# A graph attention kernel on 8 cores: two code paths in one block, and the last addition on GpSimd

### What is the reference?

```python
def layer(h, adj, W, a):                      # layer 1 takes W transposed and a as a vector
    Wh = h @ W
    e = leaky_relu((Wh @ a1)[:, None] + (Wh @ a2)[None, :], 0.2)
    attention = softmax(where(adj > 0, e, -9e15), axis=1)
    return elu(attention @ Wh)

h = maximum(layernorm(x), 0); x = x + layer(h, adj, W0, a0)
h = maximum(layernorm(x), 0); x = x + layer(h, adj, W1, a1)
return x
```

### What was edited?

The fast and the general path are put in one block, so that each engine comes to its branch when its own part of the fast path is done, after a wait for the verdict. The verdict is made between the two halves. The last addition of each half goes to GpSimd; the subtraction of 1 in it is made earlier, on the first layer's result `xs`, once on VectorE. The stores stand behind SyncE's branch.

```diff
-        stored = nc.alloc_semaphore("stored")
-        fast(nc, x, adj, w, out, fast_int, ident, wblk, stored)
-        general(nc, x, adj, out, fast_int, ident, wblk, stored)
+        result = ctx.enter_context(nc.sbuf_tensor("result", [P, NB, F], F32))
+        out_ready = nc.alloc_semaphore("out_ready")
+        decided = nc.alloc_semaphore("decided")
+        block = ctx.enter_context(nc.Block())
+        fast(nc, block, x, adj, w, fast_int, ident, wblk, result, out_ready, decided)
+        general(nc, block, x, adj, out, fast_int, ident, wblk, result, out_ready, decided)
...
# fast: SyncE
-            for h in range(2):
-                n = slice(h * HB, (h + 1) * HB)
-                sp.wait_ge(out_ready, h + 1)
-                sp.dma_start(out[:, n], ex[:, n]).then_inc(stored, 16)
...
# fast: GpSimd
+            def put_out(h):
+                n = slice(h * HB, (h + 1) * HB)
+                pool.wait_ge(rest_ready, h + 1)
+                pool.wait_ge(ex_ready, NG + 1 + h)
+                nc.gpsimd.tensor_tensor(ex[:, n], ex[:, n], sq[:, n], ALU.add).then_inc(out_ready, 1)
...
             invert(MB + NG - 1)
+            for h in range(2):
+                put_out(h)
...
# fast: VectorE
-                nc.vector.tensor_copy(fast_int[0:1], verdict[:, 3:4])
+                nc.vector.tensor_copy(fast_int[0:1], verdict[:, 3:4]).then_inc(decided, 1)
...
-                then(stt(sq[:, n], v[:, n], 0.0, xs[:, n], ALU.max, ALU.add))
-
-            def put_out(h):
-                n = slice(h * HB, (h + 1) * HB)
-                dve.wait_ge(ex_ready, NG + 1 + h)
-                stt(ex[:, n], ex[:, n], -1.0, sq[:, n], ALU.add, ALU.add).then_inc(out_ready, 1)
+                stt(sq[:, n], v[:, n], 0.0, xs[:, n], ALU.max, ALU.add).then_inc(rest_ready, 1)
...
                     centre(MB + q)
+                    if q == 0:
+
+                        then(ts(xs[:, 0:NB], xs[:, 0:NB], -1.0, None, ALU.add))
...
             finish(0)
+            decide()
             finish(1)
-            put_out(0)
-            put_out(1)
-            decide()
...
# general: all engines
         def when_needed(eng):
+            eng.wait_ge(decided, 1)
             return eng.If(eng.value_load(fast_int[0:1, 0:1], min_val=0, max_val=1) < 1)
...
# general: SyncE
                 sp.wait_ge(tile_done, len(tiles))
-                sp.dma_start(out, y[:]).then_inc(stored, 16)
-                sp.wait_ge(stored, 16)
-            sp.wait_ge(stored_fast, 32)
+            for h in range(2):
+                n = slice(h * HB, (h + 1) * HB)
+                sp.wait_ge(out_ready, h + 1)
+                sp.dma_start(out[:, n], y[:, n]).then_inc(stored, 16)
+            sp.wait_ge(stored, 32)
```

More of the change, by code:

```diff
@@ L76, in build, with fast @@
         wblk = ctx.enter_context(nc.sbuf_tensor("wblk", [2 * F, 2, 2 * (F + 2)], F32))
-        stored = nc.alloc_semaphore("stored")
-        fast(nc, x, adj, w, out, fast_int, ident, wblk, stored)
-        general(nc, x, adj, out, fast_int, ident, wblk, stored)
-def fast(nc, x, adj, w, out, fast_int, ident, wblk, stored):
+        result = ctx.enter_context(nc.sbuf_tensor("result", [P, NB, F], F32))
[4 more added lines that the diff above has]
+        general(nc, block, x, adj, out, fast_int, ident, wblk, result, out_ready, decided)
+def fast(nc, block, x, adj, w, fast_int, ident, wblk, ex, out_ready, decided):
     _, JB, F = x.shape
@@ L150, in fast @@
         xm = v
-        ex = sb("ex", [P, NB, F])
         hn = ex
@@ L254, in fast @@
         x1_ready = sem("x1_ready")
-        out_ready = sem("out_ready")
         most_ready = sem("most_ready")
         span_exp = sem("span_exp")
+        rest_ready = sem("rest_ready")
         flags_ready = sem("flags_ready")
         counted = sem("counted")
-        block = ctx.enter_context(nc.Block())
         def u32(t):
@@ L1332, in _, with general @@
             finish(0)
+            decide()
             finish(1)
-            put_out(0)
-            put_out(1)
-            decide()
-def general(nc, x, adj, out, fast_int, ident, wblk, stored_fast):
+def general(nc, block, x, adj, out, fast_int, ident, wblk, y, out_ready, decided):
     _, JB, F = x.shape
@@ L1341, in general @@
     PB = out.shape[1]
+    HB = PB // 2
     TILES = (JB, PB)
@@ L1360, in general @@
         x1 = sb("x1", [P, JB, F])
-        y = sb("y", [P, PB, F])
         hT = sb("hT", [F2, JB // 2, P])
@@ L1435, in _ @@
             with when_needed(sp):
-                sp.wait_ge(stored_fast, 32)
+                sp.wait_ge(out_ready, 2)
                 sp.dma_start(x0[:], x).then_inc(x_in, 16)
@@ L1451, in _ @@
             with when_needed(pool):
-                pool.wait_ge(stored_fast, 32)
+                pool.wait_ge(out_ready, 2)
                 nc.gpsimd.memset(mhalf[:], -0.5).then_inc(set_up, 1)
@@ L1488, in _ @@
             with when_needed(pe):
-                pe.wait_ge(stored_fast, 32)
+                pe.wait_ge(out_ready, 2)
                 for layer, t, n in tiles:
@@ L1510, in _ @@
             with when_needed(act):
-                act.wait_ge(stored_fast, 32)
+                act.wait_ge(out_ready, 2)
                 for layer, t, n in tiles:
@@ L1602, in _ @@
             with when_needed(dve):
-                dve.wait_ge(stored_fast, 32)
+                dve.wait_ge(out_ready, 2)
                 for layer, t, n in tiles:
```

### What did one profiled run look like?

How to read it: one execution, slowest core, us unless ns; L and a number is a source line. 1 busy time by engine, 2 the same in 40 slices (tenths; PEclk the granted TensorE clock), 3 DMA queues, 4 the chain that set the end, 5 groups by cost and what they waited for, 6 DMA issues and landing times.

```text
span 861.1 us, 22049 instructions; the slowest of 8 cores (853.0 to 861.1 us)
## 1 busy us (share of the span) xinstructions
PE 650.0 (75%) x9602; PEld 632.6 (73%) x9602; DVE 682.9 (79%) x933; ACT 721.2 (84%) x851; POOL 99.4 (12%) x158
## 2 busy tenths in 40 slices
PE   1488887785988589694977688985877768676893
PEld 0378787775988589694977678885877768676883
DVE  3689879959897789768987698967889697969676
ACT  0499999779787979689998999869987999588853
POOL 4321000100001000100101000010001000100110
PEclk9979999998999799988998889987989969888997
DMA  9999999999999999999999999999999999995800
GB/s 147 84 86 87 85 87 85 87 86 79 81 86 87 87 86 87 86 87 86 86 87 86 85 86 88 86 86 86 87 87 83 87 88 86 87 86 53 69 9 15
DMA packets 19252, 71.03 MB, mean 82 GB/s; under 512 B 2128, under 2 KB 2512, under 8 KB 19024
## 3 DMA queue, kind: packets, MB, share of 16 engines
q0 software_dynamic: 18432, 67.12, 93.4%
q1 hardware_dynamic: 576, 2.36, 1.0%
q10 hardware_dynamic: 144, 0.10, 0.1%
HBM read 270.63 MB, written 0.26 MB: 315 GB/s over the span
## 4 chain that ended last, share of the span: by engine, by line
ACT 36%; DVE 21%; PE 17%; DMA 13%; issue 10%; POOL 2%; ACTq 0%; DVEq 0%; SPq 0%
ACT a L545 23%; PE acc L795 12%; DMA ring<-adj 11%; DVE a L1071 5%; ACT late L580 5%; DVE a L1063 4%; ACT kept L563 3%; DVE entries L1053 2%; DMA xs<-x 2%; DVE R L1121 2%; POOL stats L429 2%; PE acc L842 1%; ACT kept L591 1%; PE S L757 1%; PE S L744 1%
## 5 line engine op out<-in xcount | busy, mean ns | idle before, releaser
L795 PE MATMUL acc<-G,a 128*128 128x130 f16 x7904 | 539.0, 230 | 104.7 <-DVE a L1071 99.4
L795 PEld LDWEIGHTS acc<-G,a 128*128 128x128 fp8e4 x7904 | 516.9, 103 | 114.2 <-DVE a L1071 101.2
L545 ACT ACTIVATE a<-srow,bigd 128x1024 uint8<-128x1024 f32 x448 | 475.3, 1142 | 26.6 <-PE acc L795 26.6
L1063 DVE TENSOR_TENSOR a<-ring,a 128x1024 uint32<-128x1024 uint32 x98 | 119.7, 1222 | 94.8 <-ACT a L545 85.2
L424 POOL DMA_DIRECT2D ring<-adj x107 | 57.3, 535 | 618.6 <-DVE a L1071 610.6
L1053 DVE TENSOR_TENSOR entries<-entries,ring 128x1024 uint32<-128x1024 uint32 x99 | 120.7, 1219 | 0.0
L1071 DVE TENSOR_TENSOR a<-ring,a 128x1024 uint32<-128x1024 uint32 x98 | 119.4, 1219 | 0.0
L817 PE MATMUL S<-late 128*128 128x130 f16 x384 | 51.1, 222 | 19.2 <-issue 19.2
L580 ACT ACTIVATE late<-srow,bigd 128x1024 uint8<-128x1024 f32 x56 | 59.5, 1138 | 0.0
L817 PEld LDWEIGHTS S<-late 128*128 128x128 fp8e4 x384 | 38.2, 100 | 20.3 <-issue 20.3
L817 PE MATMUL S<-late,kept 128*128 128x130 f16 x384 | 51.4, 224 | 0.0
(11 more groups left out here) (163 smaller groups left out, 608.5 us busy)
## 6 DMA issues: line engine op xcount, KB each, us to landing
ring<-adj POOLq DMA_DIRECT2D x107, 512.0 KB, 22.8
kept<-adj POOLq DMA_DIRECT2D x16, 512.0 KB, 59.2
late<-adj POOLq DMA_DIRECT2D x5, 512.0 KB, 94.2
xs<-x SPq DMA_DIRECT2D x1, 1792.0 KB, 15.2
xs<-x SPq DMA_DIRECT2D x1, 256.0 KB, 3.4
out<-ex SPq DMA_DIRECT2D x2, 128.0 KB, 1.8
wp<-weights ACTq DMA_DIRECT2D x1, 98.0 KB, 3.5
```

Of the source, the lines that this page charges most:

```text
L545: r = nc.scalar.activation(to[:, b], srow_of(0, g)[:, 0:rows], ACT.Relu, bias=bigd[0][:, blocks * l + b:blocks * l + b + 1], scale=BIG)
L795: r = nc.tensor.matmul(chunk(g, k), tile[:, n, b * P:(b + 1) * P].bitcast(FP8), G0[:, near_blocks * l + n, c].rearrange("p t e -> p (t e)" ...
L1063: tts(u32(to), u32(tile), u32(to), ALU.bitwise_and).then_inc(a1_ready, 1)
```

### How long did it take before?

| | |
|---|---|
| time, median of 3 (us) | 865.5 |
| the profiled execution: its own time (us) | 864.14 |
| the profiled execution: span of the slowest core (us) | 861.1 |
| spans of the 8 cores (us) | 853.0 to 861.1 |
| busy, share of the span: PE / DVE / ACT / POOL | 75% / 79% / 84% / 12% |
| DMA engines, adjacency queue | 93.4% |

### What was expected?

Adjacency loads and three engines bound most of the kernel, VectorE's chain and 5.3 us with no engine busy its end. The sum, -1.4 us with a few tenths given back, gave 864.3 us, between 862.2 and 866.3.

### Did it help?

The kernel needs nearly the same time, 0.3% less.

| | before | changed |
|---|---|---|
| time, median of 16 runs each (us) | 866.34 (864.68 to 868.79) | 863.70 (861.47 to 866.52) |
| ratio | | 0.997, 95% interval 0.996 to 0.998 |
| profiled execution: its own time / longest span (us) | 864.14 / 861.1 | 863.48 / 861.5 |
| time less longest span (us) | 3.04 in this execution; 2.9 to 3.9 in 52 further runs, median 3.48 | 1.96 to 2.12 in 16 runs, median 2.02 |

What follows compares the result with a forecast made beforehand.

Steps and rivals of the forecast that it cites:

- a few tenths given back: Mid-kernel: the new pass over the first layer's result on VectorE was to return a few tenths of the 1.4 us.
- The step that was to bring the gain: At the kernel's end: the span was to end near 859.7 instead of 861.1 us, 1.4 us earlier.
- the expected term: The -1.4 us at the end of the span, from one meeting less and two additions (0.86 us) off VectorE.
- The span's end: After the last row: GpSimd arrives at about 858.9, one meeting and the end take about 0.8 us, so near 859.7.
- one meeting: At the end, all engines met, loaded the verdict, branched and met again; one of these meetings was to go.
- Only GpSimd was to have load and branch still ahead at the end: After its addition, near 856.1, GpSimd still loads the verdict and branches, about 2.5 to 3 of the 5.3 us.
- GpSimd's addition: At the end GpSimd adds 256 columns in an estimated 0.6 us, its work ending near 856.1.
- The store lands 1.8 us after its issue: Chain beside GpSimd's at the end: the output store lands at about 858, 1.8 us after issue.
- The pass that subtracts 1: Mid-kernel, once on VectorE over the first layer's result: at most 0.69 us, much of it perhaps hidden.
- The rival: At the end GpSimd starts load and branch at 856.1, not 855.8, gaining nothing; pass exposed: about 866.5 us; no own chance.

### Why the prediction came out near the time, and where its sum was wrong

The prediction was 864.3 us: 865.5 us before, less 1.4 us read off the end of the span, with a few tenths given back. Measured were 863.7 us, 2.6 us below before (1.7 to 3.5), and 1.8 below (0.5 to 3.1) when the changed kernel ran again. Direction and range held. The step that was to bring the gain failed; that the number came out near was luck: the expected term gave nothing, and one of the same size that the prediction did not have took its place.

**Main cause of the gain.** What the runs show is that the time of an execution less its longest span became shorter, from a median of 3.48 us in 52 runs of the kernel before to 2.02 and 2.04 us in 28 runs of the changed one. It comes with putting both paths in one block: with the single block alone, the verdict last, the additions on VectorE and the stores ahead of the branch, it was 1.91 us, and 1.82 with the stores behind the branch as well; with two blocks and only the additions moved to GpSimd it stayed 3.35 us. The prediction had no term for it. Why one block makes it shorter is not settled, and that it is time behind the last instruction is itself only argued. In the traces of the three kernels with two blocks, one to four instruction fetches begin after the last instruction on each of the 24 cores, and in those of the one-block kernels none does on 34 of 40. But the time does not follow the fetches. With one block and the additions on VectorE a fetch did begin after the end on six cores, and ended 0.7 to 0.9 us after it, with 1.8 us behind the span; with two blocks and the additions on GpSimd the fetches ended 2.3 to 2.4 us after the last instruction, before 1.1 to 1.7, with no more time behind the span. So that fetches behind the end are the cause is not shown.

**The span's end: expected 1.4 us earlier, in fact unchanged.** From the final reduction of the flags to the last instruction, called the tail here, the eight cores took 13.19 us in the mean before and 13.23 after. The prediction took one meeting away (right in kind; before, 0.35 us passed from VectorE's last row to TensorE's load of the verdict) and gave GpSimd, behind its addition, 2.5 to 3 us for loading the verdict and branching. Those took 0.95 us, most of it while the addition still ran, so that GpSimd was through 0.2 us behind it. What the prediction left out was GpSimd's drain, the instruction at the end of its part of the block, which has no row in the views: 4.56 us. In the kernel before that drain was reached when GpSimd's own work ended, at about 837 us, and nobody waited for it. The single block puts it behind the wait for the verdict, and the late addition moves it on to 8.49 us after the flags' reduction, so it ends at 13.04 and the span with it. With the additions back on VectorE the drain was over at 9.4, the tail was 12.06 us and the kernel took 861.48 us, against 862.94 for the changed kernel, each beside a kernel before of 864.3 us. With the additions on GpSimd in two blocks the drain stood in front of the verdict's load and of TensorE's branch: the tail was 4.3 us longer and the kernel took 869.68 us.

**Only GpSimd was to have load and branch still ahead at the end.** Right for TensorE, not for VectorE. Before, TensorE's branch over the general body took 3.3 to 3.8 us at the very end; in the changed kernel it starts behind the verdict between the halves and is over 8.1 to 8.5 us after the flags' reduction, well ahead of the end at 13.2. VectorE comes to its branch only behind the second half, at 7.4, and to its drain at 10.5 to 11.0; only GpSimd's drain hid that, and once the additions were back with VectorE, its drain came last on three cores and ended the span there. In the kernel before no instruction fetch begins for 16 us, and then four begin 0.8 to 1.4 us behind these branches, on all eight cores, before the engines go on. The Trainium skill, "Runtime: NRT & Kernel Launch", section "Instruction fetch mechanics", says that a taken branch to a target outside the pages held forces a fetch before execution goes on; the trace agrees where the body skipped is long: 3.5 us on TensorE, while GpSimd, whose body is short, went on within 0.2 us.

**GpSimd's addition, estimated at 0.6 us, its end at 8.3 us after the flags' reduction.** It took 0.72 us, and ended at 8.27. That the end fitted so well was in part luck: ScalarE's last exponential ended at 7.4, not at 7.6, and the addition began 0.14 us behind it and took 0.1 us longer.

**The store lands 1.8 us after its issue.** It took 2.7 us now. SyncE passed its wait at 11.2 to 12.0 us, where 10.2 was expected; since the drain ends later, that cost nothing.

**The pass that subtracts 1: at most 0.69 us, partly hidden.** It took 0.42 us; with it alone the time was 1.0005 of before (0.999 to 1.002), so no cost is seen.

**The rival, that load and branch make up nearly all of the 5.3 us at the end,** was right for TensorE in the kernel before: 0.5 us load, about 0.4 of register work and check and a 3.5 us branch. But it wanted GpSimd to be held by them, and GpSimd was held by its drain. As the rival said, the span ended no earlier; its 866.5 us was wrong, since it too had no term behind the span, and counted the pass as exposed.

**What stays open.** Tail and the time behind the span explain 1.4 us. The first comparison measured 2.6, with 1.7 as the lower end of its interval; the second, 1.8, holds 1.4, and there the medians lie 1.4 us apart (862.94 and 864.30) while the longest spans have the same median, 860.9 us. The unexplained 1 us thus belongs to the first comparison. There the kernel before took 866.34 us, against 864.3 in the two later sets of its runs, and the changed kernel moved less, from 863.70 to 862.94. Why is not known; a change in the body is not ruled out by the intervals, but the traces show none, and the subtraction and the buffer's place alone brought nothing.

### What carries over to other kernels?

Each engine's program ended here with a drain, an instruction which isn't busy time and has no row. Before late work is given to an engine that "has nothing to do", or a wait is put at its end, count from its last instruction to the meeting: on GpSimd that was 4.56 us here, more than the 0.86 us of additions that were taken off VectorE. Where the last row of a timeline and the span's end are microseconds apart, look at the instruction records of the sequencers for that stretch, and at the time less the span as a term of its own. And place a branch over a long body so that nothing urgent stands behind it: with the verdict last and the stores behind SyncE's branch, the first store was issued 2.6 to 3.8 us after the branch, and the kernel took 866.61 us, against 862.39 with the stores ahead of it.

### What did the runs show of the hardware?

- GpSimd's first drain behind work took 4.557 us in every kernel with one block, whether its last operation had ended 0.2 us or 14 us before; where it began while an operation still ran, it ended 4.58 us after that operation (5.685 us before, 5.33 with two blocks and the additions on GpSimd). A second one with no work in between took 0.05 us.
- A branch over the general path's body cost TensorE 3.3 to 3.8 us, VectorE 2.9 to 3.9 us from its branch to its drain, and SyncE 2.5 to 3.8 us to its next instruction; ScalarE and GpSimd went on within 0.5 and 0.2 us.
- Stores issued behind such a branch landed 1.8 to 3.1 us after their issue (a core's median of two; 2.4 or more on 30 of 32 cores), stores issued ahead of it 1.7 to 1.9 us. Why isn't known; no run separated it.
